# Causal attention with LoRA experts on 8 cores: row-max units by blocks of 32 queries and four heads, and the last row maxima moved in two halves

## The diff under test

Stacks 2 and 3 (the last two) get their maxima in another shape. A unit is now 32 queries of four heads: four matmuls, one for each head, each into its own 32 partitions of the bank (a column tile), over the keys up to the diagonal: 128, 256, 384 or 512 of them in the diagonal chunk, 512 ahead of it. There are 24 units per stack as before, 16 of them with the diagonal; GpSimd makes a second causal strip (bf16) for them. Partition p now holds head p/32 and query p mod 32. To bring the maxima into rows, VectorE multiplies them by a table that spreads each over four columns (one per head), splits them in two bf16 parts, and a matmul with a folding matrix takes the place of the transpose; VectorE makes the two tables at step 3. The units of the last stack are spread over 14 steps of the third stack instead of 11. Its max rows move in two halves: heads 0 to 3 after 12 units, heads 4 to 7 two steps after the last unit (three before); the last stack's scores wait for the first half at its first step and for the second half at its fifth, the first that uses heads 4 to 7. Units are placed after odd steps only, half of them ahead of PV and half behind it, for all stacks.

Left out of the diff: the new input of query positions with its declaration and load, the semaphores, and the host code that builds it.

```diff
--- before.py
+++ after.py
 
 UNITS = [(j, i, c) for j in range(HT) for i in range(QT) for c in range(i + 1)]
 NU = len(UNITS)
-LAST_UNITS = TT + 3
+
+SLOTTED = (2, 3)
+BLOCK_UNITS = [(gg, a, c) for gg in range(2) for a in range(TT) for c in range(a // 4 + 1)]
+HALVED = NT - 1
+HALF = NU // 2
+LAST_UNITS = TT + 6
+ROWSETS = [(t, None) for t in range(HALVED)] + [(HALVED, 0), (HALVED, 1)]
+
+SLOT_TABLES_STEP = 3
+
+
+def block_unit(v):
+
+    gg, a, c = BLOCK_UNITS[v]
+    w = OWN * SHARES * (a % 4 + 1) if c == a // 4 else CH
+    return gg, a, c, w, gg * TT + a
+
 
 EARLY = (NU, 20, 14, 8)
 
         if t + 2 < NT:
             items += [("max rows", t + 1)] + [("max unit", t + 2, v) for v in range(2, EARLY[t + 2])]
         else:
+            items.insert(HALF - EARLY[t + 1] + 2, ("max rows", t + 1))
             steps = steps[:LAST_UNITS]
-            after_step[steps[-1] + 3].append(("max rows", t + 1))
+            after_step[steps[-1] + 2].append(("max rows", t + 2))
         whole, done, at = sum(width(p) + P for p in steps), 0, 0
         for p in steps:
             done += width(p) + P
+            if p % 2 == 0:
+                continue
             upto = len(items) * done // whole
             after_step[p] += items[at:upto]
             at = upto
+        assert at == len(items)
     for o in range(NO):
         p = LAST_STEP[o] + OUT_LAG
         (after_step[p] if p < NS else tail).append(("out", o))
...
         ident = sb("ident", [P, P])
         ident_b = sb("ident_b", [P, P], BF16)
         strip = sb("strip", [P, CH])
+        block_strip = sb("block_strip", [P, CH], BF16)
         k_rows = sb("k_rows", [TT + MROWS, L], BF16)
         q_rows = sb("q_rows", [TT, NQ], BF16)
-        qpos_col = sb("qpos_col", [P, 1])
+        qpos_col = sb("qpos_col", [P, 2])
         qpos_blocks = sb("qpos_blocks", [TT, OWN])
         bias_qk = sb("bias_qk", [P, 2, NT])
         bv_col, rb_row = sb("bv_col", [P, KC]), sb("rb_row", [P, E])
         mf = sb("mf", [P, HT * QT])
         mb = sb("mb", [P, MROWS * HT * QT], BF16)
         mt = sb("mt", [MROWS * HT * QT, P], BF16)
+        slots, fold = sb("slots", [P, HG]), sb("fold", [P, OWN], BF16)
+        mfx, mbx = sb("mfx", [P, HT * TT]), sb("mbx", [P, MROWS * HT * TT], BF16)
+        ms = sb("ms", [MROWS * HT * TT, OWN], BF16)
         junk = sb("junk", [P, RING, CH], BF16)
         rt = sb("rt", [P, 9, QT, E])
         rs = sb("rs", [P, 6, QT])
...
 
         block = ctx.enter_context(nc.Block())
 
-        def load_max_rows(queue, t):
-            queue.wait_ge(s_emptied, EMPTIED["max rows", t])
-            n = HT * QT
+        def load_max_rows(queue, r):
+            t, h = ROWSETS[r]
+            queue.wait_ge(s_emptied, EMPTIED["max rows", r])
             for m in range(MROWS):
-                queue.dma_start(qs[MAX_ROW + m:MAX_ROW + m + 1, t, :, :].rearrange("p j l -> p (j l)"),
-                                mt[m * n:(m + 1) * n, :]).then_inc(s_mrow, 16)
+                row, n = qs[MAX_ROW + m:MAX_ROW + m + 1, t, :, :], HT * QT
+                if t in SLOTTED:
+                    n, half = HT * TT, HG * TT
+                    if h is None:
+                        source = ms[m * n:(m + 1) * n, :]
+                    else:
+                        row, source = row[:, h * HG:(h + 1) * HG, :], ms[m * half:(m + 1) * half, :]
+                else:
+                    source = mt[m * n:(m + 1) * n, :]
+                queue.dma_start(row.rearrange("p j l -> p (j l)"), source).then_inc(s_mrow, 16)
 
         @block.sync
...
             for u in CUT_AFTER:
                 for what, n in CUT_AFTER[u]:
                     (weight_low if what == "w" else wv_low)(n)
+            pool.wait_ge(s_pos, POS)
+            pool.tensor_scalar(block_strip[:, :], kpos_row[:, :], qpos_col[:, 1:2], NEG, ALU.is_gt, ALU.mult).then_inc(s_bstrip, 1)
             for p in range(NS):
                 if DIAG[p]:
 
             def unit_max(x):
 
                 _, t, v = x
+                if t in SLOTTED:
+                    _, a, c, w, col = block_unit(v)
+                    if c == a // 4 and t == SLOTTED[0]:
+                        dve.wait_ge(s_bstrip, 1)
+                    filled(x)
+                    dst, scores = mx[:, t, c, col:col + 1], ring_bank(x)[:, 0:w]
+                    if c == a // 4:
+                        dve.tensor_tensor_reduce(junk[:, AT[x] % RING, 0:w], scores, block_strip[:, CH - w:CH], 1.0, LOW, ALU.add,
+                                                 ALU.max, dst).then_inc(s_emptied, 1)
+                    else:
+                        dve.tensor_reduce(dst, scores, AX.X, ALU.max).then_inc(s_emptied, 1)
+                    return
                 j, i, c = UNITS[v]
                 dst = mx[:, t, c, j * QT + i:j * QT + i + 1]
                 filled(x)
 
             def max_parts(t):
 
+                if t in SLOTTED:
+                    slotted_parts(t)
+                    return
                 n = HT * QT
                 dve.wait_ge(s_emptied, EMPTIED["max unit", t, NU - 1])
                 dve.tensor_tensor(out=mf[:, :], in0=mx[:, t, 0, :], in1=mx[:, t, 1, :], op=ALU.max).then_inc(s_mf, 1)
                 dve.tensor_copy(mb[:, 0:n], mf[:, :]).then_inc(s_m1, 1)
                 dve.wait_ge(s_m1, t + 1)
                 dve.tensor_tensor(out=mb[:, n:2 * n], in0=mf[:, :], in1=mb[:, 0:n], op=ALU.subtract).then_inc(s_mb, 1)
+
+            def slot_tables():
+
+                dve.wait_ge(s_pool, IDENT_CONSTS)
+                dve.tensor_reduce(slots[:, :], ident[:, :].rearrange("p (b n) -> p b n", b=HG), AX.X, ALU.max).then_inc(s_slots, 1)
+                dve.tensor_reduce(fold[:, :], ident_b[:, :].rearrange("p (b n) -> p n b", b=HG), AX.X, ALU.max).then_inc(s_slots, 1)
+
+            def slotted_parts(r):
+
+                t, h = ROWSETS[r]
+                whole = h is None
+                gg0, gg1 = (0, HT // HG) if whole else (h, h + 1)
+                c0, c1, e0, e1 = gg0 * TT, gg1 * TT, gg0 * HG * TT, gg1 * HG * TT
+                n, at = e1 - e0, (0 if whole else MROWS * e0)
+                dve.wait_ge(s_emptied, EMPTIED["max unit", t, NU // 2 - 1 if h == 0 else NU - 1])
+                dve.tensor_tensor(out=mf[:, c0:c1], in0=mx[:, t, 0, c0:c1], in1=mx[:, t, 1, c0:c1], op=ALU.max).then_inc(s_mf, 1)
+                dve.wait_ge(s_mf, r + 1)
+                dve.wait_ge(s_slots, 2)
+                shape = [P, gg1 - gg0, HG, TT]
+                dve.tensor_tensor(out=mfx[:, e0:e1].rearrange("p (g b a) -> p g b a", b=HG, a=TT),
+                                  in0=mf[:, c0:c1].rearrange("p (g a) -> p g a", a=TT).unsqueeze(2).to_broadcast(shape),
+                                  in1=slots[:, :].unsqueeze(1).unsqueeze(3).to_broadcast(shape), op=ALU.mult).then_inc(s_mfx, 1)
+                dve.wait_ge(s_mfx, sum(ROWSETS[q][0] in SLOTTED for q in range(r + 1)))
+                dve.tensor_copy(mbx[:, at:at + n], mfx[:, e0:e1]).then_inc(s_m1, 1)
+                dve.wait_ge(s_m1, r + 1)
+                dve.tensor_tensor(out=mbx[:, at + n:at + 2 * n], in0=mfx[:, e0:e1], in1=mbx[:, at:at + n],
+                                  op=ALU.subtract).then_inc(s_mb, 1)
 
             def normalise(x):
 
             def empty(x):
                 if x[0] == "max unit":
                     unit_max(x)
-                    if x[2] == NU - 1:
+                    if x[1] == HALVED:
+                        if x[2] in (HALF - 1, NU - 1):
+                            slotted_parts(HALVED + x[2] // HALF)
+                    elif x[2] == NU - 1:
                         max_parts(x[1])
                 elif x[0] == "max rows":
                     filled(x)
                     if x[1]:
                         dve.wait_ge(s_mrow, 16 * MROWS * x[1])
-                    dve.tensor_copy(mt[:, :], ring_bank(x)[0:MROWS * HT * QT, :].bitcast(BF16)[:, 0:P]).then_inc(s_emptied, 1)
+                    if ROWSETS[x[1]][0] in SLOTTED:
+                        n = MROWS * (HT if ROWSETS[x[1]][1] is None else HG) * TT
+                        dve.tensor_copy(ms[0:n, :], ring_bank(x)[0:n, 0:OWN]).then_inc(s_emptied, 1)
+                    else:
+                        dve.tensor_copy(mt[:, :], ring_bank(x)[0:MROWS * HT * QT, :].bitcast(BF16)[:, 0:P]).then_inc(s_emptied, 1)
                 elif x[0] == "out":
                     normalise(x)
 
...
                                   op=ALU.add).then_inc(s_out, 1)
 
             for p in range(NS):
+                if p == SLOT_TABLES_STEP:
+                    slot_tables()
                 if p == LAST_ROUND:
 
                     dve.wait_ge(s_xq, 16 * (QT + 1))
             def fill(x):
                 if x[0] == "max unit":
                     _, t, v = x
-                    j, i, c = UNITS[v]
                     if v == 0:
                         stack_loaded(t)
                     bank = ring_free(x)
+                    if t in SLOTTED:
```

(31 more changed lines are left out.)

## The program it belongs to

```python
x = x + attention(layernorm(x), Wq, bq, Wk, bk, Wv, bv, Wo, bo)   # x: 2 x 1024 x 512, f32
x = x + experts(layernorm(x), router_w, router_b, A, Bm)

def attention(x, ...):             # 32 heads of 16 dims, causal
    q, k, v = (x @ W.T + b).reshape(b, l, 32, 16).transpose(0, 2, 1, 3)
    scores = where(causal, q @ k.T / sqrt(16), -inf)
    return (softmax(scores) @ v).transpose(0, 2, 1, 3).reshape(b, l, d) @ Wo.T + bo

def experts(x, ...):               # 8 experts of rank 16, scaling 8 / 16
    probs = softmax(x @ router_w.T + router_b)
    topv, topi = top_k(probs, 2)   # gates: topv / sum(topv), placed in w
    h = einsum('nd,erd->ner', x, A)
    return einsum('ner,eor->no', h * w[:, :, None], Bm) * 0.5
```

## Baseline

| | |
|---|---|
| time, median of 3 runs (lowest, highest) | 163.62 us (163.42 to 163.67) |
| the profiled execution's own time | 163.25 us |
| its span (slowest core) | 161.2 us |
| spans of the 8 cores | 160.1 to 161.2 us |
| mean granted TensorE clock of the cores | 0.972 to 0.985 |
| TensorE busy | 143.5 us (89%) |
| TensorE weight load | 98.0 us (61%) |
| VectorE busy | 111.0 us (69%) |
| ScalarE busy | 78.5 us (49%) |
| GpSimd busy | 46.1 us (29%) |
| DMA | 17.35 MB, mean 108 GB/s |

### One profiled run, no edit

One profiled execution on the slowest core, in us unless ns is written; L12 is line 12 of the kernel. 1 busy time (PEld: TensorE's weight loads), 2 busy tenths in 40 slices (PEclk: granted clock), 3 DMA queues, 4 the chain that ended last, 5 costly groups with the idle time before them and its releaser, 6 DMA issues.

```text
span 161.2 us, 3546 instructions; the slowest of 8 cores (160.1 to 161.2 us)
## 1 busy us (share of the span) xinstructions
PE 143.5 (89%) x1328; PEld 98.0 (61%) x1328; DVE 111.0 (69%) x295; ACT 78.5 (49%) x152; POOL 46.1 (29%) x110
## 2 busy tenths in 40 slices
PE   0379999999999999997999999999996999997833
PEld 0369868887567766663566656466654866674521
DVE  3898776663998969878999897979894221225452
ACT  3136887843104334123577485848673366573210
POOL 4475936720003301100042323222225220231100
PEclk9999999999999999999999999999999599999975
DMA  4799866547983444264654696000000000000003
GB/s 136 209 311 294 269 179 176 150 131 212 247 215 85 96 120 67 47 188 124 161 67 52 159 212 240 1 6 0 4 0 6 2 4 0 0 4 0 0 8 123
DMA packets 15892, 17.35 MB, mean 108 GB/s; under 512 B 2620, under 2 KB 12348, under 8 KB 15620
## 3 DMA queue, kind: packets, MB, share of 16 engines
q1 hardware_dynamic: 15876, 17.14, 40.2%
HBM read 7.93 MB, written 0.52 MB: 52 GB/s over the span
## 4 chain that ended last, share of the span: by engine, by line
PE 74%; DVE 9%; ACT 6%; DMA 5%; issue 2%; POOL 1%; SPq 1%; DVEq 0%; ACTq 0%
PE banks L963 13%; PE banks L1018 12%; PE banks L1065 12%; PE banks L1050 9%; PE banks L1022 9%; PE banks L1073 5%; DMA ks<-in_x 4%; PE banks L1025 4%; DVE junk L757 2%; PE banks L974 2%; PE banks L1111 2%; DVE mx L760 2%; ACT xh L537 1%; PE banks L924 1%; PE banks L1100 1%
## 5 line engine op out<-in xcount | busy, mean ns | idle before, releaser
L651 ACT ACTIVATE pt<-banks 128x512 f32<-128x512 f32 (+3 forms) x72 | 40.3, 601 | 22.5 <-PE banks L1050 22.4
L757 DVE CUSTOM_DVE_ANT_0 junk<-banks,strip 128x512 bf16<-128x512 f32 x64 | 42.6, 685 | 5.9 <-PE banks L963 5.8
L963 PE MATMUL banks<-ks,qs 96*128 96x512 bf16 x96 | 36.3, 387 | 1.3 <-DVE mx L760 0.8
L526 POOL TENSOR_SCALAR_AFFINE_SELECT pt<-pt 32x128 f32<-32x128 f32 x64 | 19.9, 316 | 58.5 <-ACT pt L651 57.8
L1050 PE MATMUL banks<-qs,ks 106*128 106x128 bf16 (+7 forms) x288 | 27.2, 220 | 0.9 <-DMA qs<-mt 0.7
L1050 PEld LDWEIGHTS banks<-qs,ks 106*128 106x128 bf16 x288 | 20.7, 99 | 10.8 <-issue 3.7
L1065 PE MATMUL banks<-pt,vg 128*32 128x128 f32 (+7 forms) x576 | 23.9, 283 | 1.1 <-POOL pt L526 1.1
L760 DVE TENSOR_REDUCE mx<-banks 128x1 f32<-128x512 f32 x32 | 22.0, 687 | 0.5 <-PE banks L963 0.2
L497 POOL TENSOR_TENSOR w_lo<-ks,w_hi 128x512 fp32r<-128x512 f32 x8 | 10.3, 1286 | 29.8 <-ACT w_hi L551 29.8
L963 PEld LDWEIGHTS banks<-ks,qs 96*128 96x128 bf16 x96 | 9.3, 97 | 15.6 <-DVE mx L757 5.3
L1065 PEld LDWEIGHTS banks<-pt,vg 128*32 128x32 f32 x576 | 13.3, 111 | 7.6 <-issue 2.3
(11 more groups left out here) (95 smaller groups left out, 188.3 us busy)
## 6 DMA issues: line engine op xcount, KB each, us to landing
ks<-split SPq DMA_DIRECT2D x48, 128.0 KB, 2.4
ks<-in_x SPq DMA_DIRECT2D x8, 256.0 KB, 6.5
qs<-split SPq DMA_DIRECT2D x24, 64.0 KB, 2.0
ks<-in_wk SPq DMA_DIRECT2D x4, 256.0 KB, 6.8
ks<-in_wq SPq DMA_DIRECT2D x4, 256.0 KB, 5.7
ks<-in_wv SPq DMA_DIRECT2D x1, 1024.0 KB, 9.9
wo_sb<-in_wo SPq DMA_DIRECT2D x1, 1024.0 KB, 9.3
xq_sb<-in_xq SPq DMA_DIRECT2D x2, 256.0 KB, 4.0
```

Source lines behind the costliest of these rows:

```text
L526: pool.affine_select(out=blk, in_=blk, compare_op=ALU.is_ge, fill=0.0, base=0, pattern=[[0, HG], [1, OWN]], channel_multiplier=-1).then_in ...
L651: act.activation(dst, src, ACT.Exp, scale=Q_SCALE).then_inc(s_exp, 1)
L757: dve.tensor_tensor_reduce(junk[:, AT[x] % RING, :], ring_bank(x), strip[:, :], 1.0, LOW, ALU.add, ALU.max, dst).then_inc(s_emptied, 1)
L963: pe.matmul(bank, qs[0:TERMS, t, j, i * P:(i + 1) * P], ks(t)[0:TERMS, j, c * CH:(c + 1) * CH], start=True, stop=True).then_inc(s_filled, 1)
```

## Expected

The max-unit stage was taken to follow TensorE, VectorE close behind. 1.0 + 1.5 + 1.7 + 1.0 - 1.0 = 4.2 us gained, 3.6 taken for small waits: 160.0 us, range 157.8 to 163.0.

## Measured

Change in run time: -0.39%.

| | before | after |
|---|---|---|
| median of 20 runs each | 163.59 us | 163.46 us |
| lowest to highest | 163.06 to 164.02 us | 161.71 to 167.05 us |
| profiled execution: time, span of the slowest core | 163.25, 161.2 us | 165.62, 163.8 us |
| spans of the 8 cores | 160.1 to 161.2 us | 158.3 to 163.8 us |

The ratio of after to before is 0.9961 (95% interval 0.9943 to 0.9978): 0.4% or 0.64 us faster, where 3.6 us had been forecast. The new kernel is not uniformly faster but scattered: in the profiled execution five of its eight cores end earlier than any core did before (158.3 to 159.5 us against 160.1 and more), one at 160.6 us, and two later than all of them.

A forecast was written before the change was run, and what follows sets the result against it.

The forecast's parts named there:

- the start of the last stack's scores: Where scores wait for max rows: 1.7 us idle plus 1.0 us clock back, 1.0 us against for late asking.
- granted clock: Means matmuls behind the last stack's wait for max rows: 1.0 us lost to half speed would come back.
- max rows that are asked for late: Last stack's last rows, asked for behind four VectorE operations: a charge of 1.0 us against the gain.
- idle time for the wait on the rows' DMA: TensorE idle at the last stack's start, 1.7 us estimated: work of about 3 us over the wait wins it back.
- The units themselves: Last two stacks' 48 units: 1.0 us gained on the path through VectorE, some 1.5 us on TensorE.
- 0.2 us per diagonal unit on VectorE: 32 units narrowed from 512 to a mean of 320 keys: 0.2 us less each, 6.4 us in all, mostly shadowed.
- the price on TensorE: Four column-tile matmuls per unit at a mean of 384 keys: 0.18 us against 0.21, some 1.5 us over 48.
- The other side: Tiled loads, matmuls and switches cost TensorE 0.32 us a unit, not 0.21: 5.3 us more, 166.2 us; slower given 0.13.

## Review

### Why the prediction was wrong

The forecast was 160.0 us (157.8 to 163.0), the time 163.46 us against 163.59 before, faster by 0.4% only. The direction was right, and most of the mechanisms it named are real; the size was not. Two steps of its sum failed. The larger is the start of the last stack's scores, the last of the four stacks of eight heads: the sum took 1.0 us of granted clock as won back and charged 1.0 us for max rows that are asked for late, and both were too favourable. Giving VectorE two steps more for them was worth 2.0 us. The other is a term that the sum did not have, the arrival of TensorE's own instructions, which arrive too late on some cores; mending that was worth 1.7 us by the medians and 1.1 us by the ratios.

**The step that was missing: TensorE ran out of instructions.** The prediction priced four matmuls for one by their time on the array. They are also instructions, 1,473 matmuls instead of 1,328, each with its weight load, and TensorE's program arrives in DMA packets of 16 KB. Around 79 to 87 us the packet that it needs next shares the DMA engines with 576 KB of mask rows. In the traces of before it begins at 79.0 to 85.1 us and the matmul that needs it (the 461st) runs at 87.8 to 89.0 us. After the change that matmul is reached at 86.0 to 86.7 us, about 2 us earlier in time, as TensorE goes through its program faster; the packet begins at 79.9 to 86.4 us; and TensorE resumes 2.4 to 2.6 us after the packet's begin on the four cores where it had to wait. By that measure before had 0.9 us to spare on its latest core (85.1 + 2.5 = 87.6 against 88.5). After, two cores of eight stopped for 2.3 and 2.6 us, and TensorE then ran 3.4 us at half clock, which made the group of eight steps 10.9 and 11.1 us instead of 7.2. A third core stopped for 1.2 us at a later packet, whose begin (100.0 us) fell into the bulk load of the output weights. The time is that of the slowest of eight cores, so two late ones are enough: spans of 162.2 and 163.8 us against 158.3 to 160.6 on the other six. That the mask copies are what holds the first packet was shown by copying them in two parts, with TensorE's program left as it was: the packet began at 80.7 to 81.5 us on every core, no core stopped, and the time was 161.74 us. Of the 20 executions of the four kernels with the copies in two parts none took over 162.4 us, where seven of 20 of the change took 164.3 us or more. The same edit moved the bulk load later, so the share of the second stop in the gain is not known. The Trainium skill, Runtime: NRT & Kernel Launch, Instruction fetch mechanics, says that each engine's sequencer fetches its program through a DMA queue of its own in 16 KiB blocks, and that the cost of a block boundary is mostly hidden. The packets in this trace agree with the first; the stop of 2.58 us shows that it was not hidden here.

**The larger cause: the price of asking late for the last rows was too low.** The prediction gave back 1.7 us of idle time for the wait on the rows' DMA and charged 1.0 us for rows that are asked for late behind four VectorE operations. Measured, the DMA wait did go, but TensorE waits 1.2 us for those operations, and the last group of eight steps before the last stack's scores takes 8.50 us against 8.64: 0.14 us gained where 0.7 was forecast. The clock came back on some cores only: 1.0 us was to come back from it, but a wait of 1.2 us in a stretch with other small ones still brought the half clock on some cores (in the profiled executions two of eight, and five of eight with the masks in two parts, against seven of eight before), and the eight steps behind it took 1.1 to 1.5 us longer there. The time is that of the slowest core, so one such core is enough. With the units done two steps earlier and the rows asked for at the same step, that wait was gone, no core had the half clock there, and on top of the split mask copies the time fell from 161.74 to 159.71 us. So by the medians the two causes are worth 1.7 us (instructions) and 2.0 us (late rows), 3.7 together, where the forecast missed by 3.5; by the ratios 1.1 and 2.1 us, 3.1 together.

**The units themselves** were forecast at 2.5 us (1.0 through VectorE, 1.5 on TensorE). Five groups of the main loop went from 37.48 to 36.21 us, 1.3 us. In the kernel with the mask copies split and the last rows asked for in time, putting the old units of 128 queries back cost 2.1 us by the ratios (161.94 against 159.71 us). The 0.2 us per diagonal unit on VectorE was right, and so was the price on TensorE, 0.18 us forecast for a mean of 384 keys: ahead of PV the four matmuls take 0.22 us with 512 keys and 0.17 us with 384. A part went to waits that the change made: TensorE waits 1.5 to 2.0 us in six to eight places for exponentials, because all units now sit after odd steps. Yet that placement pays: with the units after every step the waits fell to 0.4 us and the time rose by 2.2 us, because TensorE then changes 42 times instead of 23 between matmuls on the whole array and on column tiles, at about 0.1 us each way. The Trainium skill, TensorEngine Tiling (Array Packing), Key Properties, says that changing the tiling mode drains TensorE while tiles of one mode run independently. The traces agree with both: 0.33 us for a unit between scores against 0.22 us ahead of PV, and four matmuls on column tiles in 0.22 us, where one on the whole array took 0.23 us before. Placed next to PV, which is tiled already, the units add no switch (23 changes against 24 before).

**The last max rows in two halves** are the larger part of what was gained. With them in one piece again TensorE waited 2.6 to 3.5 us for their DMA on every core, with half clock on all of them, and the kernel was 1.2% slower than before (ratio 1.0121 against 0.9961 of the change). So the new units alone, with the rows in one piece, were a loss.

**The other side** that the prediction named, 0.32 us of TensorE for a unit through issue and switches, did not come as a loss, though its price exists: a unit of 512 keys with whole-array matmuls behind it takes 0.32 to 0.33 us. The placement next to PV, which the prediction did not count as the reason, kept the number of switches where it was. That more instructions could cost by being late rather than by being executed was not among its rivals.

What stays open: why the packet is held on some cores and executions and not on others (its begin spreads over 6.5 us after the change, over 6.1 before). The traces show only that it spreads while the 576 KB are under way and not (0.9 us) with a third of them. That the bulk load holds the later packet was not tried by itself.

### What to carry to other kernels

Before an edit that multiplies an engine's instructions, or makes it run through them faster, look in the trace for the packets of its instruction queue and for what bulk copies are issued just ahead of them: a big copy that is not needed yet (here two thirds of the mask rows) can go later; no wait for them appeared. Idle time with "issue" as its releaser in the middle of a group of like instructions, on some cores and not on others, is what this looks like. And where the time is that of the slowest of eight cores, price what happens on some cores as if it happened always; compare all cores, since the fastest ones show what the edit itself did.

### What the runs showed that I had not expected

- An engine's program can arrive too late on one core and not on its neighbour: the same 16 KB packet began between 79.9 and 86.4 us on eight cores of one execution. From the begin of a packet to the matmul that had waited for it, it was 2.2 to 2.7 us in all the traces.
- The six stops of 2.3 to 2.9 us (two each in the change, with the units over 12 steps and with the rows in one piece) were each followed by half clock, for 3.4 us on four cores and 6.8 us on two. That cost another 1.3 us on top of the stop, and 2.3 to 2.8 us on those two. The profile's clock rows of the change, core 2 and core 0 (40 slices of the span):

```profile
PEclk9999999999999999999999599999999699999995
```

```profile
PEclk9999999999999999999999999999999999999997
```

- Bunching tiled matmuls next to other tiled ones was worth 2.2 us, although it makes TensorE wait 1.7 us for ScalarE: a change between matmuls on the whole array and on column tiles costs about 0.1 us, in either direction.
- Rows moved in pieces of 64 bytes were usable 3.2 to 4.1 us after VectorE's copy began, against 2.6 us for the longer pieces before; that the size of the pieces is the reason was not shown.
